# Products that nobody reads, placed in TensorE's waits in a two-layer decoder kernel

**Trace summary.** The page is one execution under the profiler, slowest core; times in us unless marked ns, Lnnn a source line. Parts: engine busy times, 40 slices in busy tenths (PEclk is TensorE's granted clock), DMA queues, the critical chain, the costliest instruction groups (busy, mean ns, idle before and its releaser), DMA issues.

```text
span 1392.2 us, 27638 instructions
## 1 busy us (share of the span) xinstructions
PE 1247.0 (90%) x9826; PEld 1071.0 (77%) x9826; DVE 1004.3 (72%) x2479; ACT 752.3 (54%) x1781; POOL 251.1 (18%) x338
## 2 busy tenths in 40 slices
PE   5999999979999999999999999999888999979518
PEld 4889888868788777887778778787677777769518
DVE  5975776656667777777777777777777985676984
ACT  5653535335655555555555555555545764425862
POOL 2433333326000000000000000000034444110100
PEclk9999999989999999999999999999999999989859
DMA  9200101041000000000000000000020003310001
GB/s 286 67 1 5 43 1 46 0 155 48 1 12 12 12 13 11 0 12 11 12 11 11 1 11 12 11 0 1 1 61 2 3 2 114 103 30 0 1 0 48
DMA packets 34547, 40.65 MB, mean 29 GB/s; under 512 B 4889, under 2 KB 29066, under 8 KB 34442
## 3 DMA queue, kind: packets, MB, share of 16 engines
q1 hardware_dynamic: 33614, 39.24, 9.1%
q10 hardware_dynamic: 828, 0.14, 0.1%
HBM read 35.36 MB, written 4.01 MB: 28 GB/s over the span
## 4 chain that ended last, share of the span: by engine, by line
PE 50%; DVE 17%; issue 6%; ACT 4%; POOL 1%; DVEq 0%; DMA 0%; SPq 0%; ACTq 0%; POOLq 0%
PE bank L791 8%; PE bank L793 7%; PE bank L792 7%; PE bank L1014 4%; PE bank L1004 3%; PE bank L996 3%; PE bank L972 3%; ACT prob L1695 2%; DVE nmx L2375 2%; DVE amax L2574 2%; PE bank L1248 2%; DVE kTl L2146 2%; PE bank L1386 1%; PE bank L1266 1%; DVE prob L2392 1%
## 5 line engine op out<-in xcount | busy, mean ns | idle before, releaser
L1695 ACT ACTIVATE prob<-bank,nmx 100x361 f32<-100x361 f32 x256 | 142.5, 560 | 202.9 <-DVE nmx L2375 198.8
L2375 DVE TENSOR_REDUCE nmx<-bank 100x1 f32<-100x361 f32 x256 | 124.1, 526 | 62.6 <-PE bank L996 61.6
L695 POOL TENSOR_TENSOR frstd<-fmoments,eps 100x1 f32<-100x1 f32 x32 | 6.2, 194 | 645.0 <-DVE fmoments L2318 645.0
L791 PE MATMUL bank<-cxTh,wxkh 128*128 128x362 f32 x256 | 99.9, 390 | 9.3 <-DVE kTl L2146 8.2
L2392 DVE TENSOR_SCALAR prob<-prob,rsum 100x361 f32<-100x361 f32 x256 | 92.9, 405 | 4.5
L1004 PE MATMUL bank<-ident,prob 100*128 100x100 f32 (+1 forms) x768 | 89.6, 252 | 0.6 <-DVE prob L2392 0.5
L1004 PEld LDWEIGHTS bank<-ident,prob 100*128 100x128 f32 (+1 forms) x768 | 84.5, 151 | 6.2 <-DVE prob L2392 1.9
L791 PE MATMUL bank<-wxvh,cxTh 128*128 128x512 f32 (+1 forms) x192 | 84.4, 440 | 1.6 <-DVE vv L2298 1.2
L793 PE MATMUL bank<-cxTh,wxkl 128*128 128x362 f32 x256 | 84.1, 329 | 0.0
L792 PE MATMUL bank<-cxTl,wxkh 128*128 128x362 f32 x256 | 83.8, 327 | 0.0
L1014 PE MATMUL bank<-pT,vv 128*64 128x100 f32 (+1 forms) x1536 | 81.5, 255 | 1.7 <-ACT pT L1689 0.6
(11 more groups left out here) (432 smaller groups left out, 3703.6 us busy)
## 6 DMA issues: line engine op xcount, KB each, us to landing
cx<-in_ctx_dram SPq DMA_DIRECT2D x32, 128.0 KB, 2.1
xc<-in_ctx_dram SPq DMA_DIRECT2D x32, 128.0 KB
parked_weights<-parking SPq DMA_DIRECT2D x9, 256.0 KB, 5.6
mask_i<-in_mask_BxS_ik_dram SPq DMA_DIRECT2D x16, 141.0 KB
w<-in_L_attn_W_dram SPq DMA_DIRECT2D x2, 1024.0 KB, 13.5
cx<-in_ctx_dram SPq DMA_DIRECT2D x16, 105.0 KB, 2.0
xc<-in_ctx_dram SPq DMA_DIRECT2D x16, 105.0 KB
x<-in_x_dram SPq DMA_DIRECT2D x4, 400.0 KB
```

What stands on the lines that cost most here:

```text
L791: pe.matmul(o, wh, mh, start=start, stop=False)
L1695: nc.scalar.activation(prob[:, h % 4, :], bank[S_BANKS[e]][0:T, 0:S], ACT.Exp, bias=nmx[:, h:h + 1], accum_out=psum_[:, h:h + 1]).then_inc ...
L2375: nc.vector.tensor_reduce(nmx[:, h:h + 1], bank[S_BANKS[e]][0:T, 0:S], AX_X, ALU.max, negate=True).then_inc(xa_max, 1)
```

**Timings so far.**

- time, median of 3 runs: 1394.85 us (1392.35 to 1399.29)
- time of the profiled execution: 1394.02 us
- its span: 1392.2 us
- TensorE busy: 1247.0 us (90%)
- VectorE / ScalarE / GpSimd busy: 1004.3 / 752.3 / 251.1 us
- longest wait of TensorE for the output's largest value: 24.65 us, to 1348.50
- its wait for the low part of the output's first half: 4.06 us, to 1353.36
- its wait for the largest value of the rows: 3.50 us, to 1242.24
- its wait for the second group's quantised rows: 2.58 us, to 1249.40
- GpSimd at 316.71 and 320.45 us: 2.00 us (line 618), 3.51 us (line 620), both on the chain

**Task.**

```python
x = x + _L0_attn_ref(_layernorm(x), ...)    # below
x = x + _L0_xattn_ref(_layernorm(x), ctx_1024, ...)
x = x + _L0_ffn_ref(_layernorm(x), ...)
x = x + _L1_attn_ref(_layernorm(x), ...)
x = x + _L1_xattn_ref(_layernorm(x), ctx_1024, ctx_1024, ..., mask)
x = x + _L1_ffn_ref(_layernorm(x), ...)     # below

def _L0_attn_ref(x, ...):
    y = _layernorm(x, ln1_g, ln1_b)
    # q, k, v, g: four projections 256 -> 1024; g is a sigmoid
    # state = decay * state + k_t * v_t ; out_t = g_t * q_t * state * scale
    o = outs @ Wo + bo
    x2 = x + o
    h = _layernorm(x2, ln2_g, ln2_b)
    ff = gelu(h @ W1 + b1) @ W2 + b2
    return x2 + ff

def _L1_ffn_ref(x, w_gate, w_up, w_down):
    x = act_qdq(x)                     # scale = max|x| / 32767, over all of x
    up = act_qdq(x @ lpbq_dequant(w_up).T)
    gate = act_qdq(x @ lpbq_dequant(w_gate).T)
    gate = act_qdq(gate * fixed_qdq_u16(sigmoid(gate)))
    o = act_qdq(gate * up)
    return o @ lpbq_dequant(w_down).T
```

**Modification.** A helper issues a number of products of 128 x 128 weights with 512 columns into one whole bank, with start and stop set, no semaphore raised and no reader. Twenty-three stand in the last group of the first sublayer (4, 13 and 6, bank 0), 13 around the first `to_all` of the gated feed-forward (8 and 5, bank 0) and 24 around the last `to_all` (15 and 9, bank 5). Some have waits of their own, for the bank's last reader or for the weights that they read. The wait for the down weights, `f1_w` 6, moves ahead of the last `to_all`.

```diff
@@ -818,6 +818,11 @@
                         mm = pe.transpose(o[:, q * P:(q + 1) * P], blocks[q], ident[:])
                 mm.then_inc(prep_t, 1)
 
+            def idle_products(o, weights, columns, count):
+
+                for _ in range(count):
+                    pe.matmul(o[:, 0:512], weights, columns, start=True, stop=True)
+
             KINDS = ((wk0h, wk0l, K_BANK0, l0_ka), (wg0h, wg0l, G_BANK0, l0_ga), (wv0h, wv0l, V_BANK0, l0_vd),
                      (wq0h, wq0l, Q_BANK0, l0_qd))
 
@@ -929,17 +934,24 @@
                 heads_summed(first + KC - 2)
                 if follows:
                     project(first + KC, (0, 1))
+                if not follows:
+                    pe.wait_ge(l0_ka, KC * NG)
+                    idle_products(bank[K_BANK0], w1h[:, 0, 0:P], w1h[:, 0, 0:512], 4)
                 heads_summed(first + KC - 1)
                 if follows:
                     project(first + KC, (2, 3))
                 else:
                     pe.wait_ge(prep_c, len(JOBS))
                 sums_back(2 * g)
+                if not follows:
+                    idle_products(bank[K_BANK0], w1h[:, 0, 0:P], w1h[:, 0, 0:512], 13)
                 if follows:
                     project(first + KC + 1, range(4))
                     project(first + KC + 2, (0, 1))
                 pe.wait_ge(l0_u, g + 1)
                 transposes(u0, SIDE_BANK0, l0_t)
+                if not follows:
+                    idle_products(bank[K_BANK0], w1h[:, 0, 0:P], w1h[:, 0, 0:512], 6)
                 if follows:
                     project(first + KC + 2, (2, 3))
                 for c in range(KC):
@@ -1388,6 +1400,8 @@
                     mm.then_inc(x1_u, 1)
 
             in_slots(pe, pe_slot)
+            pe.wait_ge(f1_w, 4)
+            idle_products(bank[0], wgh[:, 0, 0:P], wgh[:, 0, 0:512], 8)
             pe.wait_ge(x1_x, B)
 
 
@@ -1428,6 +1442,7 @@
                     mm.then_inc(ln_t, 1)
 
             to_all(0, T)
+            idle_products(bank[0], wgh[:, 0, 0:P], wgh[:, 0, 0:512], 5)
             row_transposes(0)
             row_transposes(1)
             pe.wait_ge(f1_w, 4)
@@ -1439,8 +1454,11 @@
                     to_all(GATE, P)
             to_all(UP, P)
             to_all(PRODUCT, P)
+            pe.wait_ge(f1_w, 6)
+            pe.wait_ge(f1_o, NG - 1)
+            idle_products(bank[5], dnh[:, 0, 0:P], dnh[:, 0:2, :].rearrange("p k n -> p (k n)"), 15)
             to_all(OUTPUT, P)
-            pe.wait_ge(f1_w, 6)
+            idle_products(bank[5], dnh[:, 0, 0:P], dnh[:, 0:2, :].rearrange("p k n -> p (k n)"), 9)
             for b in range(B):
                 o = bank[D_BANKS[b % len(D_BANKS)]]
                 pe.wait_ge(f1_lo, b // 2 + 1)
```

**Forecast.** TensorE waits for chains on VectorE, ScalarE and GpSimd, then works at the lower clock. Savings of 3.7, 1.5 to 2, and 1.2 plus 0.3 us sum to 6.7 to 7.2, cut to 5.3: 1389.5 us, range 1385 to 1394.5.

**Outcome.** About level: a run takes 0.34% less time than it did.

| | before | after |
|---|---|---|
| time, median of 20 runs each | 1392.26 us (1388.55 to 1399.29) | 1388.02 us (1383.10 to 1391.01) |
| ratio, 95% interval | | 0.9966 (0.9955 to 0.9976) |
| time of the profiled execution, its span | 1394.02, 1392.2 us | 1390.45, 1388.7 us |
| TensorE busy | 1247.0 us | 1261.5 us |

The three runs known ahead of the prediction are among the twenty of before; their median, 1394.85 us, was 2.6 us above that of the twenty. The medians are 4.2 us apart; the ratio, which is not that of the two medians, makes it 4.7 us, with an interval of 3.3 to 6.3.

What follows compares the result with a forecast made beforehand.

Steps and rivals of the forecast that it cites:

- last group: Last group of the first sublayer: 18 products save 2.7 us, the transposes between them about 1, so 3.7 us.
- The sign: Whole kernel: faster, by 5.3 us, to 1389.5 us.
- the likeliest case: Whole kernel: time within 0.5% of before, chance 0.72; faster by more 0.24, slower by more 0.04.
- the gate head: Start of the gated feed-forward: about 9 gate products and the transposes and reduction ahead save 1.5 to 2 us.
- the down head: Start of the down projection: 12 products at half clock save 1.2 us, the reduction ahead 0.3.
- the sum: Savings claimed at all three places together, 6.7 to 7.2 us, before the cut to 5.3 us.
- The case against: Last group: clock does not hold, 13 products take 5.5 us, 6 take 2.6; time 1396.5 us; no separate chance given.
- A part taken back by GpSimd: Behind the first hidden tiles: GpSimd's splits, one of 2.00 us and one of 3.51, take part of the gain.

**Why the prediction was right, and which of its terms were off.**

**The main cause.** In the last group of the first sublayer TensorE waited three times (1.96, 4.60 and 2.45 us), its granted clock stood at 1.2 instead of 2.4 GHz from 294.6 to 298.0 and from 301.5 to 311.7 us, and the useful work behind the waits ran at half speed. Products of 512 columns that nobody reads, placed in these waits, had the useful work run at full clock: from the last head sum to the end of the first hidden tiles (291 to 316 us in the kernel before) 3.43 us went in the kernel after, where the clock was low for 3.4 us, and 3.52 to 3.55 us in all four other executions that held these products, where it was never low. With the 37 products of the gated feed-forward alone that stretch changed by +0.10, and with all 60 products in place but 16 columns wide by +0.03 us, and that kernel took 1391.35 us against 1391.16 us (ratio 1.0004, 0.9987 to 1.0022). So it is the array kept at work that gives the time, not the moved waits or the order of instructions. The clock of the whole program says the same over all runs: its median was 0.964 in 29 runs of the kernel before and 0.962 in 23 more, 0.964 with 16 columns, 0.967 with the last group's 23 products alone, 0.968 with the feed-forward's 37 alone and 0.972 in the kernel after. Which of the three waits needs its products was not run.

**The total.** Forecast were 1389.5 us, 5.3 under the three known runs and 2.8 under the median of all twenty; measured were 1388.02 us, a ratio of 0.9966 or 4.7 us less. The sign, the likeliest case (within 0.5%) and the size held. That the size came so near is in part luck: the gate head was put more than 1 us too high, the down head came in one execution of four, and of the two causes for which 1.4 to 1.9 us were taken off the sum (GpSimd, and a gate head that keeps the low clock) only the second acted. By the traces, without the stretch ahead of the change, the kernel after was 0.8 us shorter than the kernel before in one execution and 3.6 us in the other, so part of the 4.7 us is not accounted for.

**Last group, forecast 3.7 us: held, with 3.4 to 3.6.** Eighteen products at 0.33 us became 0.18, and the transposes between them fell from 1.59 to 1.10 us. The products did fit into the waits. The case against, that the clock does not hold through them and the time becomes 1396.5 us, did not come; its own terms (13 products of 5.5 us in a wait of 4.60, 6 of 2.6 in 2.45) add 1.05 us to 1394.85 and make 1395.9, not 1396.5. In one execution the clock fell all the same, at 299.7 us, and the 6 products took 2.91 us instead of 1.4; the useful product behind them started at once at 302.85 us, its operand having been ready at 302.8, so there was no delay, but no room left either.

**A part taken back by GpSimd: missed.** The forecast took 1.4 to 1.9 us off its sum, in part because GpSimd's two splits of 2.00 and 3.51 us on the chain would swallow some of the gain. They were as long as before, and 6.16 and 6.17 us earlier, as was what stood ahead of them: they wait for the hidden tiles and move with them. What did go back was 0.3 to 0.6 us over the cross-attention, which was 0.62 to 0.82 us longer with these products against 0.20 to 0.36 without.

**Gate head (the first gate products of the feed-forward and what stands ahead of them), forecast 1.5 to 2 us: mis-sized.** The traces gave 0.57, 0.43 and 0.32 us. The step that failed was that a filled wait helps the work behind the next wait, too. The prediction named the empty wait between the two row transposes as a risk, yet left the term in the sum at full size and took off a flat 1.4 to 1.9 us for this and for GpSimd together. In that wait, 2.79 us long, the clock fell, and the first 10 gate products were as slow as the 9 before. With 9 more products in that wait the gate products ran at full clock from the first on, but the clock had fallen 2.4 us before these 9 began, they took 4.19 us at half clock, and the head gained 1.04 us in all. So that run does not settle what filling the wait is worth.

**Down head (the first products of the down projection and the small product that spreads the output's largest value), forecast 1.5 us: right in one of four executions.** The kernel after gained 1.63 us from 1280 us to its end, with 12 products at 0.12 instead of 0.21 us and a small product of 0.49 us instead of 0.79. In the three other executions with the same products in place it was 0.06 to 0.12 us: the small product stayed fast, but about 16 useful products ran at half clock instead of the 12 before, in one behind nine that ran at full. Two idle stretches of 1.6 to 2.8 us stand between and behind the products put there. In all three the clock fell after the last of them had ended, 0.2, 0.3 and 1.1 us into the useful work, and whether it falls at all differs from run to run of the same program. More products, to fill the 1.9 us that stay idle ahead of the first useful one, were not run. The Trainium skill, "TensorE: Matmul & The Clock Gate", section "What's actually happening", says of the slow products at the start of a kernel that their number is "run-variable". Here the same holds inside a kernel, 0 against 16 in two runs of one program. It also says there that the clock has only two states. The trace agrees: the products here advance one per 0.12 or one per 0.21 us, but for the one in which the clock changes.

**What the forecast did not see.** In two of five executions with the last group's products, the head of the layer 1 attention, far behind them and not changed, was 2.95 and 4.47 us longer, at a mean clock of 0.80 instead of 0.88 over 70 us. In the three others, one of them the very same program, it lost nothing. So it is not a fixed price of the change. Whether it comes more often with it stays open. The three profiles without these products show none of it. With the last group's products alone the loss stood in the trace of a usual run (1390.47 us, median 1390.85) and not in that of the fastest of thirteen (1383.28 us, median 1389.89). By time that kernel was faster by 0.1 to 4.0 us (ratio 0.9985, 0.9971 to 0.9999), which fits a gain of 3.1 us (3.5 less what the cross-attention took back) and fits one of 1.6 us (3.1 less the mean loss of the five executions, 7.42 / 5 = 1.5), too.

**What to carry to other kernels.**

Where TensorE waits a few microseconds and then has a short burst of work on the chain, look at the step of that burst: if it is twice the usual one, wide products without use in the wait right ahead can halve it, as long as they end before the operand comes even at half clock. Fill the waits ahead of the burst up to the last one and leave little of each idle: with 1.0, 1.8 and 1.4 us left the clock held in four executions of five, with 1.6 to 2.8 and then 1.9 us left it fell in three of four, and behind a last wait of 2.8 us left empty in three of three. These are three places in one kernel, not a measured limit. Judge by a stretch between two instructions that all kernels share: here 3.4 to 3.6 us were the same in five traces, while the spans of the same kernels varied by 7 us, 1381.4 to 1388.7.

**What the runs showed of the hardware.**

- The clock fell behind idle stretches of 1.9 us (with one of 1.6 to 2.8 us not long before) in three executions and not in a fourth, once behind one of 1.68 us with 1.6 us of products after it, and the fall can come after the wait, in the midst of busy work: nine down products ran at full clock behind a wait of 1.90 us, then 15 at half.
- Twenty-three products of 16 columns in the last group, with the full 128 x 128 weight load each, did not hold the clock: they were done early (13 in 1.60 us, then 3.25 us idle) and the useful work took as long as without them. Twenty-three of 512 columns saved 3.5 us.
- The unchanged first 291 us took 2.8 to 7.5 us less than in the profile of before, in the seven other profiled executions. TensorE was at its lower clock for 13.7 us of them in the profile of before, for 6.8 to 10.2 us in the five that were 2.8 to 4.2 us shorter and for 3.4 us in the two that were 6.8 and 7.5 us shorter. With such a prologue a single span cannot show an effect of 4 us.
